# The second norm of a batch moved ahead of twelve maxima on VectorE

## What was changed

In the body of VectorE's attention phase the call of the second norm moves up, from behind twelve maxima to directly behind the first norm. Nothing else is changed.

```diff
                 if live(b + 3):
                     norm_in(b + 3, s + 3)
+                if live(b - 2):
+                    second_norm(b - 2, s - 2)
                 if live(b + 1):
                     add_bias_and_max(b + 1, s + 1, 0)
                     add_bias_and_max(b + 1, s + 1, 3)
                     add_bias_and_max(b + 1, s + 1, 1)
-                if live(b - 2):
-                    second_norm(b - 2, s - 2)
                 if isinstance(b, int) and b == -3:
                     constants()
                 if live(b + 2):
```

## The computation

```python
def _layernorm(x, axis=-1, eps=1e-05):
    m = jnp.mean(x, axis=axis, keepdims=True)
    v = jnp.var(x, axis=axis, keepdims=True)
    return (x - m) / jnp.sqrt(v + eps)
...
    x = x + _L0_xattn_ref(_layernorm(x, axis=-1), ctx_1024, ctx_1024, ...)
    x = x + _L0_ffn_ref(_layernorm(x, axis=-1), ...)
...
# in _L0_xattn_ref, for each batch
scores = einsum('bhqd,bhkd->bhqk', q, k) / sqrt(dk) + bias
attn = softmax(scores, axis=-1)
out = einsum('bhqk,bhkd->bhqd', attn, v)
```

## The kernel as it stood

| before | |
|---|---|
| median time | 2576.63 us |
| the profiled execution's own time | 2576.77 us |
| its span | 2575.0 us |
| TensorE, VectorE, ScalarE, GpSimd busy, whole span | 99%, 76%, 61%, 59% |
| the same, 500 to 600 us | 99.13, 96.65, 94.42, 84.32 us of 100 |
| granted clock of TensorE, 500 to 600 us | 1.00 |
| idle of VectorE, 100 to 850 us, before the aggregates L739 and L747 and before L810 | 10.8, 10.7 and 3.4 us |
| idle of VectorE in all, 100 to 850 us, before all its groups | 26.6 us |
| GpSimd's wait for the aggregate of x1 (L307 for L739), 100 to 850 us | 84.0 us in 102 times |
| GpSimd's residual addition L323 (x plus bv) | 732 ns |

### Profiler output for the unedited kernel

One profiled execution on the slowest core, in us unless ns is written; L12 is line 12 of the kernel. 1 busy time (PEld: TensorE's weight loads), 2 busy tenths in 40 slices (PEclk: granted clock), 3 DMA queues, 4 the chain that ended last, 5 costly groups with the idle time before them and its releaser, 6 DMA issues.

```text
span 2575.0 us, 59982 instructions
## 1 busy us (share of the span) xinstructions
PE 2538.4 (99%) x19988; PEld 2185.1 (85%) x19988; DVE 1952.7 (76%) x6955; ACT 1565.8 (61%) x3467; POOL 1516.0 (59%) x1689
## 2 busy tenths in 40 slices
PE   8999999999999999999999999999999999999997
PEld 7888888888888888888888888888888888888886
DVE  8999999999999986785555566666666666666664
ACT  7899999999999994433333344444444444444443
POOL 6888888888888870000000136666666666666664
PEclk9999999999999999999999999999999999999999
DMA  4233333333333324233332356666666666666654
GB/s 130 86 97 92 92 98 94 92 92 94 93 95 92 99 80 144 99 99 99 99 99 90 97 126 119 121 120 115 118 118 117 121 121 120 122 121 123 121 97 53
DMA packets 330529, 270.67 MB, mean 105 GB/s; under 512 B 154096, under 2 KB 300912, under 8 KB 330096
## 3 DMA queue, kind: packets, MB, share of 16 engines
q1 hardware_dynamic: 279968, 198.91, 28.3%
q0 software_dynamic: 49152, 67.14, 15.7%
q10 hardware_dynamic: 1104, 0.79, 0.1%
HBM read 130.44 MB, written 102.76 MB: 91 GB/s over the span
## 4 chain that ended last, share of the span: by engine, by line
PE 87%; DVE 8%; issue 3%; ACT 1%; POOL 0%; DMA 0%; SPq 0%; DVEq 0%; ACTq 0%
PE bank L1156 39%; PE quad L1176 13%; PE quad L473 8%; PE quad L1180 7%; PE bank L449 4%; PE quad L495 4%; PE quad L413 4%; PE quad L484 3%; PE quad L427 3%; DVE sc L796 3%; PE quad L507 2%; PE quad L404 1%; PE quad L438 1%; DVE kT L776 1%; PE quad L523 1%
## 5 line engine op out<-in xcount | busy, mean ns | idle before, releaser
L1156 PE MATMUL bank<-xhi,whi 128*128 128x512 f32 x1536 | 600.1, 391 | 1.6 <-DVE nbias L1443 1.6
L1156 PE MATMUL bank<-xlo,whi 128*128 128x512 f32 x1536 | 598.4, 390 | 0.0
L1156 PE MATMUL bank<-xhi,wlo 128*128 128x512 f32 x1536 | 598.4, 390 | 0.0
L1114 POOL DMA_INDIRECT out<-yo,idx x256 | 416.2, 1626 | 253.0 <-DVE yo L1470 182.6
L1093 POOL DMA_INDIRECT inp<-normed_rows,idx x256 | 294.0, 1148 | 401.9 <-DVE xlo L1418 307.5
L1176 PE MATMUL quad<-wd_parts,hhi 128*128 128x512 f32 x1536 | 528.3, 398 | 0.0
L1266 ACT ACTIVATE nbias<-bank 128x512 f32<-128x512 f32 x384 | 228.6, 595 | 396.7 <-PE bank L1156 396.7
L1272 ACT ACTIVATE hhi<-nbias 128x512 fp32r<-128x512 f32 x384 | 243.0, 633 | 371.2 <-DVE nbias L1443 371.1
L1450 DVE TENSOR_TENSOR hlo<-nbias,hhi 128x512 fp32r<-128x512 f32 x384 | 266.0, 693 | 266.9 <-ACT hhi L1272 266.9
L796 DVE CUSTOM_DVE_ANT_0 sc<-bank,nbias 128x128 f32<-128x128 f32 x2048 | 451.6, 286 | 4.5 <-PE bank L449 3.4
L1180 PE MATMUL quad<-wd_parts,hlo 128*128 128x256 f32 x1536 | 369.3, 282 | 0.0
(11 more groups left out here) (114 smaller groups left out, 4148.2 us busy)
## 6 DMA issues: line engine op xcount, KB each, us to landing
xt<-in_x SPq DMA_DIRECT2D x128, 128.0 KB, 2.5
ct<-in_ctx SPq DMA_DIRECT2D x64, 256.0 KB, 3.3
x_rows<-x SPq DMA_DIRECT2D x128, 128.0 KB, 3.0
normed_rows<-x2w SPq DMA_DIRECT2D x128, 128.0 KB, 1.7
normed_rows_transposed<-x2T SPq DMA_DIRECT2D x128, 128.0 KB, 1.9
inp<-normed_rows_transposed SPq DMA_DIRECT2D x32, 512.0 KB, 5.7
res<-x_rows SPq DMA_DIRECT2D x32, 512.0 KB, 5.0
out<-yo SPq DMA_DIRECT2D x32, 512.0 KB, 3.3
```

What stands on the lines that cost most here:

```text
L1114: pool.indirect_dma_start(out=out_rows, in_=yo[q % 2][:, r, :], in_offset=None, out_offset=bass.IndirectOffsetOnAxis(ap=idx_e[es][:, q * R ...
L1156: last = pe.matmul(bank[:, :], w[k][ws][:, c * F + f * P:c * F + (f + 1) * P], x[s][:, c, :], start=m == 0, stop=m == len(parts) - 1)
```

## A guess before measuring

VectorE's full round was taken to bound the attention batch, though TensorE is 99.3% busy. A 0.7 us wait plus 0.3 us longer norm, taken as 0.9 us over about 126 batches, adds 113 us: 2690 us, 8 in 10 between 2632 and 2715.

## Measured

The kernel now needs 4.9% more time.

The changed kernel takes 2701.74 us (median of 4 runs, 2701.68 to 2702.87) against 2576.6 us: a ratio of 1.0487, with an interval of 1.0468 to 1.0505, so 125.1 us slower.

What follows compares the result with a forecast made beforehand.

Steps and rivals of the forecast that it cites:

- VectorE has no slack in the attention phase: Attention: VectorE 96.5% busy, its idle time nearly all ahead of aggregates and staying, so whatever lengthens its round lengthens the batch.
- The input isn't ready in the new place: VectorE behind the first norm: it idles from 506.9 to 507.6 for GpSimd's inverse root, about 0.7 us a batch.
- The norm is long because it waits for GpSimd: Second norm on VectorE: waits for GpSimd's memory access, about 1.15 us on average in the new place, 0.3 more.
- The case of a norm that falls to its sister's 413 ns: Second norm takes the first norm's 413 ns instead: net 0.7 - 0.4 = 0.3 us a batch, or 2615 us.
- The rounding down: Attention batch: the sum of 1.0 us taken as 0.9 us for small shifts that fill slack, 113 us for 126.
- The two terms: VectorE, each batch: 0.7 us idle for the inverse root plus 0.3 us of longer second norm, 1.0 us together.
- The other side: VectorE's hidden slack, a 413 ns norm and earlier x2 win back over the wait: 2570 us; faster by over 0.2%: 0.03.

Runs made afterwards that it cites:

- the wait alone: Kernel before, with VectorE's wait for the inverse root moved directly behind the first norm and the second norm left behind the twelve maxima: 2649.02 us, ratio 1.0279.

## Review

### Why the prediction was right, and the term that was mis-sized

The main cause of the 125.1 us is that VectorE stands idle for GpSimd's inverse root, 0.70 us in each of some 120 of the 128 batches, which makes the stretch from the start of the first norm to the start of VectorE's next instruction 0.77 us longer. The rest is a second norm that GpSimd's next instruction blocks for longer, 1086 for 820 ns. With the wait alone the kernel was 72 us slower; with GpSimd held back until the norm was done, 81 of the 125 us were gone, more than the added length, since that also freed the norm of the blocking that it had had before.

The prediction, 2690 us, went through these steps.

- VectorE has no slack in the attention phase, though TensorE is busier (99.3 against 96.5%). Right. With the wait alone, and the norm in its old place, the kernel took 2649.0 us, and the wait less the norm's 0.15 us gain, 0.61 us, is what the round grew by, 0.60 us. Most of the 3.5% in which VectorE stood idle, 21.5 of 26.6 us, was the 0.1 us ahead of each aggregate, and it stayed in every run.
- The input isn't ready in the new place, which costs about 0.7 us a batch. Right: it was read from the ends of the first norm and of the root, and measured 0.70 us. The instruction that could no longer start in the last 0.1 us of the first norm adds 0.07 us, which the prediction had not counted.
- The norm is long because it waits for GpSimd, and in the new place it starts just as GpSimd does, so it becomes 1.15 us. Right in mechanism, and nearly in size: it measured 1.09 us, as the norm starts 0.07 us behind its neighbour and so waits only for the rest of it. With GpSimd held until the norm was done, the norm took 413 ns and the kernel 2621.0 us. The case of a norm that falls to its sister's 413 ns had been put at 2615 us, which this run answers.
- The rounding down: the sum was 1.0 us a batch, and 0.1 us was taken off for slack that would fill. This is the step that missed. The two terms measured 1.04 us from start to start, and the steady round grew by 1.02 us (7.39 to 8.41); no slack filled. Undiscounted the sum gave 126 us for a measured 125.1; discounted, 113. That 126 comes so close has some luck in it: the sum a batch was a little low (1.0 for 1.04 us), and 126 rounds a little too many, as the wait occurs in some 120.
- The other side, that hidden slack and an earlier x2 would win back more than the wait: no. The norm comes earlier in the round, but TensorE's transposes of it stand late in its own list, and they now waited for VectorE's queries (37.7 us in 68 times, none before). There was something to win, though not by this change: with the norm behind the first four of the twelve maxima and GpSimd held, neither term was left and the kernel took 2564.3 us, 12.6 us under the one before.

The two terms don't add when each is brought in alone. The wait alone cost 72 us; the long norm with no wait ahead of it, behind the first four maxima, cost 23 us; together 95, not 125. The wait alone also shifts the two engines against each other, and the norm in its old place profited (665 for 820 ns); behind four maxima it was 58 ns shorter than in the changed kernel. In the changed kernel the norm is released by the very instruction that GpSimd's next one follows, so the two meet in every batch: none of its 90 norms in the steady state took less than 810 ns.

The Trainium skill, on the page "SBUF — State Buffer", section "Who interferes with whom", says that VectorE in a mode that takes both port pairs and GpSimd exclude one another, and that the one that starts first keeps the shared pair for its whole instruction. The traces agree: norms that start 0.07 us behind a GpSimd instruction of 1.27 or 0.73 us end 0.15 or 0.16 us behind its end, and no norm of the steady state takes more than 417 ns where GpSimd is held. The blocking is what the traces show; in which mode the norm runs they do not.

### What to carry to other kernels

Before an instruction is moved up in an engine's list, look in the trace for the end of what it needs: here the root came out 0.7 us too late, and four short instructions that stood ready covered that wait when they were put ahead of the norm. An instruction that is released by another engine starts together with that engine's next one, if that one is ready. Here the released one was then blocked every time, and a short hold of the other engine (here 0.5 us of GpSimd, which had slack) can be worth 0.67 us on the engine that bounds. Where an instruction is twice as long as a sister of the same shape, look for what ends just before it: here the difference was waiting time inside busy time, and could be won.

### What the runs showed of the hardware

GpSimd pays a little too. Its subtraction L328 that starts at 504.89, while the norm is in its last 0.19 us, takes 1.09 us, where the other one of that batch, with no norm beside it, takes 1.04 us. The mean of this line went from 1054 to 1066 ns, and is 1043 ns in the kernel with the norm behind four maxima and GpSimd held, where the two never meet.

The root that VectorE waits for may itself be held up a little. GpSimd's small addition L307 starts during VectorE's first norm, takes 0.30 us and ends at 503.07, 0.05 us behind that norm; its sister L314, of two columns, takes 0.19 us with no norm beside it. No run parts the two, so this cause is not shown.

TensorE's granted clock stayed at 1.00, the 2.4 GHz level, in the stretch from 100 to 850 us of the changed kernel, though it was busy for only 685 of the 750 us, in place of 745. No part of the loss is the clock's.
